# Node chain: both halves of the score maxima split, turned and copied once per node instead of once per half

### What does this kernel compute?

```python
q = ew[c, 0] * (nodes[in_q] @ We[eq] + be[eq])
k = ew[c, 1] * (nodes[in_k] @ We[ek] + be[ek])
v = ew[c, 2] * (nodes[in_v] @ We[ev] + be[ev])
o = _mha(q, k, v, Wq[c], Wk[c], Wv[c], Wo[c])   # softmax(qh kh^T / sqrt(dh)) vh, then @ wo
nodes[c] = act_w[c] * o + q
```

### Which lines change?

Both groups are split together in one pair of VectorE operations on 32 columns at half-step 7, when the second group is complete; turned together by four transposes to 16 rows at half-step 9, behind the value weighing; copied by one activation of 16 rows at half-step 9, behind the copy of the first group's context; and both stores stand on SyncE behind the stacking of the keys. The first group's split at half-step 15, its turn and copy at 5 and the second group's turn and copy at 11 are gone.

```diff
@@ -989,9 +989,8 @@
         qst, kst = ([sb(f"{n}{i}", [P, 4, T]) for i in range(RING)] for n in ("qst", "kst"))
         vaug = [sb(f"vaug{i}", [P, CH, MH, 2 * DH]) for i in range(RING)]
         mx = [sb(f"mx{i}", [P, MH, CH]) for i in range(2)]
-        nm = [sb(f"nm{g}", [P, CH, 2, 4], BF16) for g in range(MG)]
-        nrows = sb("nrows", [64, T])
-        nrow = [nrows[32 * g:32 * g + 8, :] for g in range(MG)]
+        nm = sb("nm", [P, CH, MG, 2, 4], BF16)
+        nrows = sb("nrows", [8 * MG, T])
         prob = [sb(f"prob{i}", [P, 4, T]) for i in range(PRING)]
         ctxu = [sb(f"ctxu{g}", [P, T]) for g in range(MG)]
         rden = sb("rden", [P, CH, 4, 1])
@@ -1020,7 +1019,7 @@
         k_stacked, q_stacked = ([count(f"{n}{i}", MG * PARTS, SLOTS // 2, 16) for i in range(2)] for n in ("k_stacked", "q_stacked"))
 
         s1_done, max_done = count("s1_done", MH * CH), count("max_done", MH * CH)
-        max_split, max_turned, max_row = count("max_split", 2 * MG), count("max_turned", MG), count("max_row", MG)
+        max_split, max_turned, max_row = count("max_split", 2), count("max_turned", 1), count("max_row", 1)
         max_stacked = [count(f"max_stacked{g}", 1, by=16) for g in range(MG)]
 
         UNITS = MG * CH
@@ -1087,9 +1086,9 @@
                         sync.dma_start(dst[s % RING][row:row + DH], src).then_inc(done[s % 2].sem, 16)
 
             def store_max(it, s, g):
-                sync.wait_ge(max_row.sem, max_row.at(it, s, g))
+                sync.wait_ge(max_row.sem, max_row.at(it, s))
                 row = GROUP_ROWS * g + SROWS
-                sync.dma_start(qst[s % RING][row:row + 2], nrow[g]).then_inc(max_stacked[g].sem, 16)
+                sync.dma_start(qst[s % RING][row:row + 2], nrows[8 * g:8 * g + 8, :]).then_inc(max_stacked[g].sem, 16)
 
             def load(it, n):
                 b = sync.snap(it * LANES + n) if n >= LANES or not isinstance(it, int) else n
@@ -1114,11 +1113,10 @@
                     load(it, LANES + t - INPUT)
                 if valid(t + 2):
                     stack(it, t + 2, qp, Q_PART, q_split, qst, q_stacked)
-                if valid(t + 1):
-                    store_max(it, t + 1, 0)
                 if valid(t + 3):
                     stack(it, t + 3, kp, K_PART, k_split, kst, k_stacked)
                 if valid(t + 1):
+                    store_max(it, t + 1, 0)
                     store_max(it, t + 1, 1)
                 if t >= 1 and last_node(t - 1):
                     load_again(it, lane(t - 1))
@@ -1237,15 +1235,15 @@
                     ve.wait_ge(s1_done.sem, s1_done.at(it, s, k))
                     ve.tensor_reduce(mx[s % 2][:, k // CH, k % CH:k % CH + 1], s1_bank[(PAIRS * s + k) % SRING], AX.X, ALU.max).then_inc(max_done.sem, 1)
 
-            def split_max(it, s, g):
-
-                ve.wait_ge(max_done.sem, max_done.at(it, s, (4 * g + 4) * CH - 1))
-
-                ve.wait_ge(max_turned.sem, max_turned.at(it, s - 1, g))
-                m = mx[s % 2][:, 4 * g:4 * g + 4, :].rearrange("p h c -> p c h")
-                ve.tensor_scalar(nm[g][:, :, 0, :], m, -1.0, None, ALU.mult).then_inc(max_split.sem, 1)
-                ve.wait_ge(max_split.sem, max_split.at(it, s, 2 * g))
-                ve.scalar_tensor_tensor(nm[g][:, :, 1, :], m, -1.0, nm[g][:, :, 0, :], ALU.mult, ALU.subtract).then_inc(max_split.sem, 1)
+            def split_max(it, s):
+
+                ve.wait_ge(max_done.sem, max_done.at(it, s, PAIRS - 1))
+
+                ve.wait_ge(max_turned.sem, max_turned.at(it, s - 1))
+                m = mx[s % 2][:].rearrange("p (g h) c -> p c g h", g=MG)
+                ve.tensor_scalar(nm[:, :, :, 0, :], m, -1.0, None, ALU.mult).then_inc(max_split.sem, 1)
+                ve.wait_ge(max_split.sem, max_split.at(it, s, 0))
+                ve.scalar_tensor_tensor(nm[:, :, :, 1, :], m, -1.0, nm[:, :, :, 0, :], ALU.mult, ALU.subtract).then_inc(max_split.sem, 1)
 
             def normalise(it, s, g):
                 ve.wait_ge(ctx_turned.sem, ctx_turned.at(it, s, g))
@@ -1278,10 +1276,8 @@
                     ahead, place = scored(t, hs)
                     if valid(ahead):
                         maxima(it, ahead, place)
-                        if place == UNITS - 1:
-                            split_max(it, ahead, 0)
                         if place == 2 * UNITS - 1:
-                            split_max(it, ahead, 1)
+                            split_max(it, ahead)
                     if hs == 1 and INPUT <= t < INPUT + LANES and valid(SLOTS):
                         input_sums(it, LANES + t - INPUT)
                     if hs == 3 and INPUT <= t < INPUT + LANES and valid(SLOTS):
@@ -1343,10 +1339,11 @@
                 ac.wait_ge(stored[n % 2].sem, stored[n % 2].at(it, n // 2 - 1))
                 ac.activation(hx[n % 2][:].rearrange("p c n -> p (c n)"), misc, ACT.Copy).then_inc(o_copied.sem, 1)
 
-            def max_rows(it, s, g):
-                ac.wait_ge(max_turned.sem, max_turned.at(it, s, g))
-                ac.wait_ge(max_stacked[g].sem, max_stacked[g].at(it, s - 1))
-                ac.activation(nrow[g], misc.bitcast(BF16)[0:8, 0:T], ACT.Copy).then_inc(max_row.sem, 1)
+            def max_rows(it, s):
+                ac.wait_ge(max_turned.sem, max_turned.at(it, s))
+                for g in range(MG):
+                    ac.wait_ge(max_stacked[g].sem, max_stacked[g].at(it, s - 1))
+                ac.activation(nrows[:], misc.bitcast(BF16)[0:8 * MG, 0:T], ACT.Copy).then_inc(max_row.sem, 1)
 
             def context(it, s, g):
                 ac.wait_ge(pv_done.sem, pv_done.at(it, s, CH * g + CH - 1))
@@ -1366,18 +1363,16 @@
                         context(it, t - 1, 1)
                     if hs == 0 and valid(t + 3):
                         keys(it, t + 3)
-                    if hs == 5 and valid(t + 1):
-                        max_rows(it, t + 1, 0)
                     if hs == 6 and t >= 1:
                         context_back(it, t - 1)
                     if hs == 7 and INPUT + 1 <= t < INPUT + 1 + LANES and valid(SLOTS):
                         first_node(it, LANES + t - INPUT - 1)
                     if hs == 9 and valid(t):
                         context(it, t, 0)
+                    if hs == 9 and valid(t + 1):
+                        max_rows(it, t + 1)
                     if hs == 10 and valid(t + 3):
                         node_queries(it, t + 3)
-                    if hs == 11 and valid(t + 1):
-                        max_rows(it, t + 1, 1)
                     if hs == 12 and valid(t + 3):
                         head_queries(it, t + 3)
                     if hs == 13 and t >= 1 and last_node(t - 1):
@@ -1454,11 +1449,11 @@
                                     start=(c == 0), stop=(c == CH - 1))
                 ins.then_inc(pv_done.sem, 1)
 
-            def turn_max(it, s, g):
-                shared(it, max_row, s, g)
-                pe.wait_ge(max_split.sem, max_split.at(it, s, 2 * g + 1))
+            def turn_max(it, s):
+                shared(it, max_row, s)
+                pe.wait_ge(max_split.sem, max_split.at(it, s, 1))
                 for c in range(CH):
-                    ins = pe.transpose(misc.bitcast(BF16)[0:8, c * P:(c + 1) * P], nm[g][:, c].rearrange("p a h -> p (a h)"), identb[:])
+                    ins = pe.transpose(misc.bitcast(BF16)[0:8 * MG, c * P:(c + 1) * P], nm[:, c].rearrange("p g a h -> p (g a h)"), identb[:])
                 ins.then_inc(max_turned.sem, 1)
 
             def turn_context(it, s, g):
@@ -1532,18 +1527,16 @@
                         turn_context(it, t - 1, 0)
                     if hs == 4 and t >= 1:
                         turn_context(it, t - 1, 1)
-                    if hs == 5 and valid(t + 1):
-                        turn_max(it, t + 1, 0)
                     if hs == 6 and t >= 1:
                         turn_back(it, t - 1)
                     if hs == 7 and INPUT + 1 <= t < INPUT + 1 + LANES and valid(SLOTS):
                         first_node(it, LANES + t - INPUT - 1)
                     if hs == 8 and t >= 1:
                         project_out(it, t - 1)
+                    if hs == 9 and valid(t + 1):
+                        turn_max(it, t + 1)
                     if hs == 10 and valid(t + 3):
                         node_queries(it, t + 3)
-                    if hs == 11 and valid(t + 1):
-                        turn_max(it, t + 1, 1)
                     if hs == 12 and valid(t + 3):
                         head_queries(it, t + 3)
                     if hs == 13 and t >= 1 and last_node(t - 1):
```

### Where does the old version spend its time?

How to read it: one execution, slowest core, us unless ns; L and a number is a source line. 1 busy time by engine, 2 the same in 40 slices (tenths; PEclk the granted TensorE clock), 3 DMA queues, 4 the chain that set the end, 5 groups by cost and what they waited for, 6 DMA issues and landing times.

```text
span 3871.8 us, 76786 instructions
## 1 busy us (share of the span) xinstructions
PE 3541.5 (91%) x22284; PEld 1591.1 (41%) x22284; DVE 2943.6 (76%) x5953; ACT 2683.1 (69%) x4834; POOL 1428.3 (37%) x1236
## 2 busy tenths in 40 slices
PE   3898898888659999998999999899999999999997
PEld 2555555555423333333333333333333333333332
DVE  3656666566348888887788888878888887888885
ACT  1655555555217888876788887668888766888885
POOL 2333333333143334344433334443433444433432
PEclk9999999999759999998999999989999988999998
DMA  1000000000133444443444444334334443344441
GB/s 28 9 17 9 17 17 9 17 17 9 36 60 60 63 65 61 66 68 59 66 63 63 62 65 72 59 61 67 60 60 68 68 66 60 59 60 66 61 62 30
DMA packets 165186, 191.81 MB, mean 50 GB/s; under 512 B 34672, under 2 KB 89200, under 8 KB 164736
## 3 DMA queue, kind: packets, MB, share of 16 engines
q1 hardware_dynamic: 150784, 184.45, 29.5%
q10 hardware_dynamic: 13952, 1.87, 0.3%
HBM read 23.66 MB, written 8.44 MB: 8 GB/s over the span
## 4 chain that ended last, share of the span: by engine, by line
PE 55%; issue 8%; DVE 4%; POOL 3%; ACT 1%; DMA 1%; SPq 0%; DVEq 0%; POOLq 0%; ACTq 0%
PE b_ps L1424 21%; PE b_ps L1453 17%; PE b_ps L1406 4%; PE b_ps L1497 3%; PE b_ps L1491 2%; PE b_ps L1505 2%; PE b_ps L1477 2%; PE b_ps L1484 2%; DVE b_mx L1238 2%; PE b_ps L1461 1%; ACT b_nrows L1349 1%; PE b_ps L1438 1%; DVE b_hx L1221 0%; DVE b_xi L1221 0%; DVE b_stats L1208 0%
## 5 line engine op out<-in xcount | busy, mean ns | idle before, releaser
L1238 DVE TENSOR_REDUCE b_mx<-b_ps 128x1 f32<-128x512 f32 x3072 | 1955.4, 684 | 361.4 <-PE b_ps L1424 339.4
L1317 ACT ACTIVATE b_prob<-b_ps 128x512 f32<-128x512 f32 x3072 | 1665.3, 594 | 400.1 <-PE b_ps L1438 390.7
L1424 PE MATMUL b_ps<-b_kst,b_qst 48*128 48x512 f32 x3072 | 1172.4, 460 | 79.8 <-DVE b_mx L1238 58.6
L1438 PE MATMUL b_ps<-b_qst,b_kst 50*128 50x512 f32 x3072 | 1164.8, 456 | 2.0 <-ACT b_prob L1317 2.0
L1424 PEld LDWEIGHTS b_ps<-b_kst,b_qst 48*128 48x128 f32 x3072 | 481.2, 191 | 971.5 <-DVE b_mx L1238 775.8
L1453 PE MATMUL b_ps<-b_prob,b_vaug 128*32 128x512 f32 x6144 | 844.2, 622 | 0.0
L1155 POOL TENSOR_TENSOR b_qp<-b_qf,b_splitter 128x512 f32<-128x512 f32 x96 | 99.9, 1041 | 1132.0 <-ACT b_qf L1333 1132.0
L1438 PEld LDWEIGHTS b_ps<-b_qst,b_kst 50*128 50x128 f32 x3072 | 482.0, 189 | 15.8 <-ACT b_prob L1317 12.2
L555 DVE TENSOR_TENSOR a_hidden<-a_ps,a_dec 128x512 f32<-128x512 f32 x256 | 174.9, 690 | 234.3 <-PE a_ps L753 134.1
L633 ACT ACTIVATE a_absd<-a_ps 128x512 f32<-128x512 f32 x256 | 152.5, 596 | 223.9 <-PE a_ps L742 203.3
L1453 PEld LDWEIGHTS b_ps<-b_prob,b_vaug 128*32 128x32 f32 x6144 | 122.1, 109 | 275.3 <-issue 187.5
(11 more groups left out here) (213 smaller groups left out, 4762.4 us busy)
## 6 DMA issues: line engine op xcount, KB each, us to landing
b_kst<-b_kp SPq DMA_DIRECT2D x576, 128.0 KB, 4.5
b_qst<-b_qp SPq DMA_DIRECT2D x576, 128.0 KB, 4.5
a_x<-in_x SPq DMA_DIRECT2D x16, 256.0 KB, 3.0
x_mid<-a_xn SPq DMA_DIRECT2D x16, 256.0 KB, 2.3
b_xi<-x_mid SPq DMA_DIRECT2D x16, 256.0 KB, 2.9
b_xo<-x_mid SPq DMA_DIRECT2D x16, 256.0 KB, 2.7
out<-b_hx SPq DMA_DIRECT2D x16, 256.0 KB, 2.6
a_modb<-mod_rows SPq DMA_DIRECT2D x16, 192.0 KB, 3.5
```

The costliest lines, as they stand in the source:

```text
L1238: ve.tensor_reduce(mx[s % 2][:, k // CH, k % CH:k % CH + 1], s1_bank[(PAIRS * s + k) % SRING], AX.X, ALU.max).then_inc(max_done.sem, 1)
L1317: ac.activation(prob[n % PRING][:, k % 4, :], s2_bank[(PAIRS * s + k) % SRING], ACT.Exp).then_inc(exp_done.sem, 1)
L1424: pe.matmul(s1_bank[(PAIRS * s + k) % SRING], qst[s % RING][rows, h % 4, c * P:(c + 1) * P].bitcast(FP32R), kst[s % RING][rows, h % 4, :]. ...
L1438: pe.matmul(s2_bank[(PAIRS * s + k) % SRING], kst[s % RING][rows, j, c * P:(c + 1) * P].bitcast(FP32R), qst[s % RING][rows, j, :].bitcast( ...
```

### How long did it take before?

| what | value |
|---|---|
| measured time, median of 3 | 3858.31 us (3854.31 to 3863.71) |
| the profiled execution: its own time, its span | 3873.67 us, 3871.8 us |
| busy: PE, DVE, ACT, POOL | 91%, 76%, 69%, 37% of the span |
| mean granted clock of TensorE | 0.953 |
| chain that ended last, by engine | PE 55%, issue 8%, DVE 4%, POOL 3%, ACT 1% |
| copy of the turned maxima (L1349, ACT) | 192 of 587 ns, 112.8 us |
| half-steps 2, 4, 5, 6, 7 of one node on TensorE | 1.24, 1.28, 1.87, 1.41, 1.66 us |
| half-steps 8, 9, 10, 11, 12 of the same node | 1.71, 1.66, 1.72, 1.86, 1.80 us |

### What was expected?

The prediction took TensorE, busy 91% of the span, as the bound. About 9 us lost in ordinary nodes against 18 us won in uneven ones gave about 9 us less: 3849 us, between 3829 and 3871.

### What happened to the run time?

The edit hardly moved the run time (+0.3%).

The changed kernel takes 3874.01 us (median of 20 runs, 3860.61 to 3881.28) where the kernel before takes 3863.95 us in the same comparison: a ratio of 1.003, 95% interval 1.0021 to 1.004. It is slower by about 10 us. The profiled execution has a span of 3876.1 us at a mean granted clock of 0.955 (before 0.953), so the clock as a whole does not tell the two apart.

A forecast was written before the change was run, and what follows sets the result against it.

The forecast's parts named there:

- a small loss in each ordinary node: TensorE's half-steps in ordinary nodes: 0.71 us added less 0.61 removed, 0.10 us lost per node, about 9 us in 96 nodes.
- a gain of 18 us in the uneven ones: Nodes with an input or output norm: 8 us from the old turns' waits plus 10 us ahead of output norms.
- The wait in half-step 10: Node queries, sharing the bank, wait for the copy behind the context copy until about 2026.97: 0.51 us per node.
- What was counted as removed: Per node, two turns of 0.20 us (half-steps 5, 11) and copy waits of 0.13 and 0.08 us: 0.61 us.
- half-step 6, taken to lose 0.13 us: Half-step 6, behind the first group's old turn, stops waiting for its copy: 1.41 us against 1.28 for half-step 4.
- The 8 us counted as won from the waits of the old turns: Uneven nodes: old turns waited 8.5 us for the normalisation and 5.1 for node queries; 8 us taken as won.
- The 10 us counted as won in the nodes with an output norm: VectorE loses a split (0.44 + 0.18 us) just ahead of TensorE's 53.6 us maxima waits: 10 us in 16 nodes.
- The way to the other side that the prediction named: TensorE's uneven-node waits merely move to another semaphore, leaving the ordinary nodes' 0.10 us: 3868 us; chance of slower 0.22.

### Why was the prediction wrong?

The prediction was a sum of two parts: a small loss in each ordinary node, about 9 us in 96 nodes, and a gain of 18 us in the uneven ones, those with an input or output norm beside them. The first was right; the second, made of a term of 8 us and one of 10 us, is where it failed.

**The main cause of the slower time: the merged copy of the maxima stands behind the context copy on ScalarE, and TensorE's node queries wait for it.** The turned maxima and the node queries use the same PSUM bank, and the program lets TensorE use it in half-step 10 only when the copy has read it. In the timeline the wait is 0.46 us of one node; the matmuls alone wait 34.3 us in 88 places of the trace, where the kernel before has no such wait. With only the two copies exchanged on ScalarE the kernel took 3854.43 us, at a ratio of 0.9995 to the kernel before (interval 0.9975 to 1.0014) where the changed kernel has 1.003, and an ordinary node took 26.15 instead of 26.42 us. With the turn and copy of the second half alone moved to that place, and nothing merged, the kernel took 3903.51 us, 1.0113 times the time before. With the merge kept and turn and copy at half-step 11, it took 3852.3 us, 0.9975 times. So merging by itself gains, and the place costs more than it gains.

**The ordinary node, predicted as 0.71 us added and 0.61 us removed, 0.10 us more: right.** The trace gives +0.662 and -0.538 in the stretches where they were expected and +0.115 us for the whole node, 26.307 to 26.422 us. The wait in half-step 10, taken as 0.51 us, is 0.46 us. What was counted as removed, 0.61 us, is 0.54: half-step 6, taken to lose 0.13 us, lost 0.06 (1.41 to 1.35 us, the mean of 48 nodes). The mechanism was right; that the sum came within 0.02 us is partly luck, since the two errors cancel. The way to read such a loss ahead of time was in the timeline before: add the durations of the two copies to the start of the first, and compare it with the point at which TensorE wants the bank.

**The 8 us counted as won from the waits of the old turns: this step failed, in the reading of its rows.** The prediction took 13.6 us of idle time ahead of the old turns (8.5 us ended by the normalisation, 5.1 us by the node queries) as waits of TensorE in the uneven nodes and counted most as saved. They are gaps ahead of the turns' weight loads, which overlap the matmuls; the matmuls of the turns have no idle time ahead of them (the last number of their row before the change, 1200 to 3700 us):

```profile
L1461 PE MATMUL b_ps<-b_identb,b_nm 128*8 128x128 bf16 x712 | 69.8, 221 | 0.0
```

Nor do they lie in the uneven nodes: all 33 gaps begin at 3264 us or later, 32 of them in the last ordinary nodes, behind the hardware loop. In the ordinary nodes ahead of that, gaps of about the same size (0.57 and 0.30 us) stand ahead of the same loads, put down to "issue". So there was nothing to win but the turns themselves, which the ordinary node's sum already had. The nodes with an input norm, which repeat in the trace within 0.05 us, agree. Four in a row took 28.85, 28.95, 28.93 and 30.61 us before and 28.71, 29.12, 29.12 and 30.78 us after: 0.39 us more in the four, about 0.10 us each in the mean, the same loss as in an ordinary node.

**The 10 us counted as won in the nodes with an output norm: this step failed too.** The prediction took the two operations of the first half's split, 0.62 us, off TensorE's 53.6 us of waits for the maxima in 16 nodes. (Of these waits 22, about 40 us, lie in output nodes; the other 24 in input nodes.) VectorE does lose the split ahead of the scaling of the output norm. In the timeline of VectorE before, one such node (start us, us, engine, line, operation):

```profile
1758.95 0.97 DVE L1246 TENSOR_SCALAR b_nm<-b_mx 128x16 bf16<-128x16 f32 x1
1759.95 0.18 DVE L1248 SCALAR_TENSOR_TENSOR b_nm<-b_mx,b_nm 128x16 bf16<-128x16 f32 x1
1760.05 3.46 DVE L1221 TENSOR_SCALAR b_hx<-b_hx,b_mv,b_rstd 128x128 f32<-128x128 f32 x4
1763.43 2.47 DVE L1238 TENSOR_REDUCE b_mx<-b_ps 128x1 f32<-128x512 f32 x4
```

and after, the same node:

```profile
1758.61 2.48 DVE L1236 TENSOR_REDUCE b_mx<-b_ps 128x1 f32<-128x512 f32 x4
1761.01 4.32 DVE L1219 TENSOR_SCALAR b_hx<-b_hx,b_mv,b_rstd 128x128 f32<-128x128 f32 x4
1765.25 2.47 DVE L1236 TENSOR_REDUCE b_mx<-b_ps 128x1 f32<-128x512 f32 x4
```

The split is gone, and the scaling takes 0.86 us longer. From the end of the reductions ahead to the end of the scaling it was 4.69 us and is 4.24 us: 0.45 us less, not the 1.15 us that the split's two operations took before. GpSimd splits the queries at that time, and VectorE's operations end when one of GpSimd's ends; the split had only taken one of these turns. The Trainium skill (GPSIMD Engine Reference, section "Specifications") says that GpSimd shares its SBUF interfaces with VectorE, with contention in some of VectorE's modes or with two SBUF inputs; the trace agrees that they contend, for an operation with a single tensor input, at 0.97 us against 0.17 us for the same form when GpSimd is idle.

Nor can the 0.45 us be found in the time. TensorE's longest wait in this node fell from 3.35 to 2.92 us, but its granted clock fell behind the wait all the same. The table by stretches of the kernel before (us, busy us of PE, PEld, DVE, ACT and POOL, granted clock, DMA) shows the wait, the 12 us behind it and the stretch after:

```profile
1760.80:1764.10 3.30, 0.01 (x2) 0.00 (x0) 3.30 (x6) 0.88 (x2) 3.14 (x5) 1.00 0.00 0
1764.20:1776.50 12.30, 12.30 (x50) 4.48 (x51) 8.22 (x15) 5.54 (x10) 7.88 (x7) 0.50 0.52 87
1778.00:1790.00 12.00, 11.92 (x70) 4.29 (x68) 9.85 (x17) 10.48 (x20) 0.00 (x0) 1.00 0.47 69
```

A clock of 0.50 is the 1.2 GHz level. The Trainium skill (TensorE: Matmul & The Clock Gate, section "What's actually happening") names these two levels, with the lower one after idling, and the trace agrees: 0.50 after 3.3 us with nearly no matmul, 1.00 later. This node took 38.2 us where an ordinary one takes 26.3; TensorE is busy through all 12.3 us at half the clock, so up to half of the difference is the clock's (an estimate from these rows). In the changed kernel the clock still falls there: 0.62 from 1766 to 1778 us. There this node took 35.8 us and the next one 38.2, where before the two took 38.2 and 35.8: single output nodes differ by more than the term.

The twelve output nodes of the trace took 436 us before and 436 us after. In the traces of all seven kernels they took 430.4 to 436.2 us in the three with a split ahead of the scaling, and 424.5 to 440.1 us in the four without one, so no gain of 10 us can be read. The measured times agree: 0.115 us in 96 nodes are 11 us, and of a loss measured as 8 to 15 us (the interval) that leaves at most 3 us won in all uneven nodes together (an estimate from these numbers), not 18. With the first half's split put back beside the merged one, the wait for the maxima went from 49.4 back to 53.6 us and that for the stacked queries from 13.6 to 8.1 us: what VectorE gives, the wait for the DMA of the queries takes, in these traces at least. The kernel then took 1.0042 times the time before (interval 1.0027 to 1.0056), which does not tell it from the changed kernel's 1.003.

**The way to the other side that the prediction named gave the right time:** it said that if the waits of the uneven nodes only move to another semaphore, the ordinary loss is left, 3868 us. It started from 3858.31 us; 0.3% more is 3870 us. For the output nodes that is what the traces show; the 8 us of the old turns did not move, they were not there.

**What stays open.** The exchange of the copies and the merge at half-step 11 won less time (medians 6 and 8 us under the kernel before) than their ordinary nodes say (0.16 and 0.17 us each, 15 and 16 us in 96 nodes). The waits for the stacked queries are longer there (12.3 and 18.0 us in the trace, against 6.6 before), which goes the right way, but the runs with the exchanged copies spread from 3842 to 3877 us (mean granted clock 0.958 and 0.959 in the two fastest, 0.948 to 0.951 in the three slowest), the profiled one was the fastest of them, and no run isolates this part. Whether the 0.62 us ahead of the output norm are worth nothing or a few us is not settled: the interval with the split put back holds both, and the traces of the output nodes differ by more than that.

### What carries over to other kernels?

When operations are merged and moved, price the new place before the saved work: follow the shared buffer to its next user, and add what already stands in the reader's queue in that half-step. Here 27, 68 and 58 us less busy time on TensorE, VectorE and ScalarE were worth less than one copy standing behind another. Before idle time ahead of a removed instruction is counted as won, see whether the matmuls or only the weight loads had it, and in which nodes it stands; the prediction's 13.6 us failed both questions. Do not count work removed ahead of a contended stretch as time won until the stretch is seen to be set by it; a whole class of nodes that repeats to 0.05 us in the trace shows it at once. And a copy that has to ask for a second store behind the turn pays for it: let it ask ahead of the turn (not tried here by itself; behind the loop, where the waits stand in that order, the copy began 0.04 us after the turn).

### What did the runs show of the hardware?

- A VectorE tensor_scalar from SBUF to SBUF that meets a running GpSimd operation ends with it: in the kernel before, 148 such operations (106 splits of the maxima, 42 scalings of the output norm) began while a GpSimd operation ran, and they ended 0.03 us after it (median; none more than 0.09 us), whatever their size: 16 columns took 0.97 us beside GpSimd and 0.17 us alone. The reductions from PSUM were not touched (0.68 us each, beside GpSimd or alone). A tiny operation moved into such a stretch cost 1.0 us per ordinary node and 2.9% of the kernel.
- A copy's other semaphore waits can delay it when they stand behind the one that is met last. With the merged turn at half-step 11 the copy of 16 rows began 0.17 us after the turn's end (by the modelled ends of the matmuls) in the 72 nodes of the hardware loop, and 0.04 us after it in the 24 nodes written out around it. In the loop the records have a register operation and a semaphore wait of ScalarE between the two (2024.92 and 2025.00, the copy at 2025.06), for the stores of both groups; behind the loop the records have these waits ahead of the one for the turn. So the number of rows does not explain it. Before the change 120 copies of 8 rows began 0.04 us after the turn, and 72, the first group's in the loop, 0.12 us after it, with one register operation between. With the merged turn at half-step 11 the delay in the loop costs 0.13 us per ordinary node (3.797 instead of 3.663 us from the node queries to the head queries), behind it nothing.
